# Routed blocks of a mixture-of-experts layer: six small buffers instead of two and three, an earlier condition on the x load, one expert's weights in three parts

## The chip, the cores and the metric

The kernel is one program on one core of a Trainium2 chip. The metric is device time in microseconds (us), from one launch to its end; smaller is better. Three runs of the kernel before gave a median of 691.91 us (690.4 to 694.44). The engines named below are TensorE (PE, matmuls), VectorE (DVE), ScalarE (ACT), GpSimd (POOL, here the issuer of indirect DMAs) and SyncE (SP, here the issuer of all other DMAs).

## The reference

The input x has 16 sequences of 128 tokens and 256 channels. Three residual layers follow each other, the last being a mixture of experts with 8 routed experts (two per token) and 2 shared ones, each with an inner width of 640.

```python
x = x + attn(layernorm(x), ...)                  # RWKV-like time mix and channel mix
x = x + wkv(w, u, layernorm(x), ctx)             # a scan over time
x = x + ffn(layernorm(x), w_router, wg, wu, wd, sg, su, sd)

# ffn, per token xt:
scores = sigmoid(xt @ w_router.T)
topk_w, topk_i = top_k(scores, 2);  topk_w /= sum(topk_w)
gate = silu(einsum('th,eih->tei', xt, wg));  up = einsum('th,eih->tei', xt, wu)
out  = sum over the token's two experts of topk_w * (gate * up) @ wd
out += the same with the shared experts sg, su, sd for every token
```

## The kernel before

The program has two parts. **The first part** takes the sequences in eight items of two sequences each and carries each item through the two attention-like layers, the router and the two shared experts. It also splits the weights of the eight routed experts into a high and a low half-precision part (raw, pair, pairs), stores these pairs to memory and loads them back as W, and it scatters every token, twice, into the tensor `rows`, sorted by expert. Each engine has its own long list of steps written out by hand, such as `c_kk(0)(3)`, and the table BANK says which PSUM bank each step of PE uses. Between the engines only semaphores order the work.

**The second part** is what the change is about. The scattered rows stand in 39 blocks of 128 rows; a block belongs to one expert. Block b goes through these steps:

- SP, `load_x`: reads the row number of the block, loads the 128 rows transposed into `m_x` (2 buffers), and loads the two ends of each row (weight and token number) into `m_ends` (2 buffers).
- PE, `gate_up`: 18 matmuls from `m_x` in three chunks (gate, up, and the rest of both). Of each group of six blocks, the first also reads three expert numbers into registers behind its first chunk, four others read one.
- ACT and DVE: silu and product into `m_h`, then its high and low part into `m_parts`. DVE also adds the row ends into `m_sum` (3 buffers) and makes the row numbers of the output, `m_to` (3 buffers).
- SP, `turn_h`: transposes `m_parts` into `m_hT` (2 buffers) by DMA.
- PE, `down`: 15 matmuls from `m_hT`, two blocks late: the order on PE is gate_up of b, down of b-2, gate_up of b+1, and so on.
- DVE, `take_y`: scales the result by `m_sum` into `m_y` (3 buffers).
- POOL, `add_to_out`: an indirect DMA that adds `m_y` to the rows of `out` that `m_to` names. Since two blocks may hit the same row, each add waits until the add before it has landed (semaphore acc_out).

On DVE the order in block b is: the two products into `m_h`, `m_sum` of b (`row_ends_of`), `m_to` of b, `m_y` of b-2, the low half of `m_parts` of b. With three buffers for `m_sum`, `m_to` and `m_y`, `row_ends_of` holds the wait for the add of block b-3; and `load_x` of block b+2 holds a wait for `m_sum` of block b, since the two buffers of `m_ends` must have been read. The 39 blocks are three single ones, then loops of six.

SP is one queue in order. Ahead of the blocks it loads the pairs of the eight experts into W; the last load (line 295, expert 7, 1,920 KB) stands behind the x loads of blocks 0 and 1 and ahead of that of block 2.

Of the kernel before, what the change touches and what calls it, by code (L numbers as in the profile page):

```python
# [19 lines left out]
P = 128  # L20
# [35 lines left out]
BANK = dict(t_k=(0, 1, 0, 2, 1, 0, 2, 2), t_v=(1, 2, 2, 2, 1, 0, 2, 1), t_r=(2, 0, 1, 2, 1, 1, 1, 1),  # L56
            c_kk0=(2, 3, 3, 3, 3, 2, 2, 3), c_kk1=(0, 1, 1, 1, 1, 0, 1, 1), c_cr=(1, 0, 1, 0, 3, 2, 3, 3),
            c_kk2=(2, 3, 3, 2, 1, 0, 0, 0), c_kk3=(0, 2, 3, 0, 0, 2, 1, 2), d_lg=(2, 3, 1, 0, 0, 2, 3, 2),
            e_g0=(2, 1, 3, 3, 3, 3, 0, 3), e_u0=(0, 2, 1, 0, 3, 3, 3, 2), e_g1=(2, 2, 3, 3, 0, 2, 2, 0),
            e_g2=(1, 3, 2, 3, 3, 0, 0, 3), e_u1=(0, 2, 3, 1, 1, 2, 2, 0), e_g3=(3, 2, 1, 2, 3, 3, 0, 1),  # L60
            e_u2=(1, 1, 0, 0, 2, 0, 3, 2), e_u3=(0, 3, 2, 1, 1, 2, 0, 1), e_g4=(3, 3, 3, 3, 0, 1, 2, 3),
            e_u4=(0, 1, 1, 2, 2, 0, 3, 3), r_prefix=(3, 1, 0, 2))

VECS = ["ln1_g", "ln1_b", "ln2_g", "ln2_b", "tm_mk", "tm_mv", "tm_mr", "cm_mk", "cm_mr", "tm_first", "w", "u"]
SEMS = """waited_dve waited_pool waited_sp consts router_in x_in xres_in ctx_in memset ident neg_first pool_consts zero_cols w_row mixes
# [11 lines left out]
def build(nc, x, ctx, vecs, attn_w, expert_w, router_w, out):  # L77
    with ExitStack() as held:
# [3 lines left out]
        for n in ("b_in", "b_ends", "b_hT", "shared_x"):  # L82
            S[n] = [held.enter_context(nc.semaphore(f"{n}{k}")) for k in range(2)]
# [59 lines left out]
        with ExitStack() as staging:  # L143
# [9 lines left out]
        kept("rest_of_staging", [P, rest_of_staging // 4])  # L153
# [83 lines left out]
        def _(sp):  # L237
# [47 lines left out]
            def load_weights(e):  # L285
                for j in range(PIECES):
                    sp.wait_ge(S["pair_out"][j], 16 * (e + 1))
                if e < over_t:
                    sp.wait_ge(S["t_x1"], ITEMS)
                elif e < over_c:  # L290
                    sp.wait_ge(S["c_x2"], ITEMS)
                else:
                    sp.wait_ge(S["d_xf"], ITEMS)
                    sp.wait_ge(S["d_x3"], ITEMS)
                sp.dma_start(W[:, e], pairs_dram[:, :, e * EXPERT_COLS:(e + 1) * EXPERT_COLS]).then_inc(S["b_weights"][e == E_R - 1], 16)

            def load_x(b, k):
# [4 lines left out]
                sp.dma_start(M["ends"][k][:], row_ends[bass.ds(at * P, P)]).then_inc(S["b_ends"][k], 16)  # L302
# [26 lines left out]
            load_residual_x(0); load_attention(2); load_attention(1); load_raw(0)(0); load_ctx(0); zero_rows(1)(0)  # L329
            zero_rows(7)(0); zero_rows(2)(0); zero_rows(6)(0); zero_rows(3)(0); zero_rows(0)(0); zero_rows(4)(0); zero_rows(5)(0)  # L330
            load_raw(1)(1); load_raw(2)(0); zero_rows(1)(1); load_residual_x(1); zero_rows(7)(1); load_x_item(2); zero_rows(2)(1)
            zero_rows(6)(1); zero_rows(3)(1); zero_rows(0)(1); zero_rows(4)(1); zero_rows(5)(1); zero_rows(1)(2); load_raw(0)(1)
            zero_rows(7)(2); load_raw(3)(1); zero_rows(2)(2); zero_rows(6)(2); zero_rows(3)(2); load_x_item(3); zero_rows(0)(2)
            zero_rows(4)(2); zero_rows(5)(2); zero_rows(1)(3); load_residual_x(2); zero_rows(7)(3); zero_rows(2)(3)
            zero_rows(6)(3); zero_rows(3)(3); zero_rows(0)(3); zero_rows(4)(3); zero_rows(5)(3); load_ctx(1); load_x_item(4)
            load_raw(1)(2); load_raw(2)(1); load_residual_x(3); turn_shared_x(0); load_x_item(5); load_raw(3)(2); store_pair(1)(2)
            load_raw(0)(2); load_ctx(2); load_raw(2)(2); store_pair(0)(2); load_raw(1)(3); store_pair(3)(2); load_residual_x(4)
            turn_shared_x(1); load_raw(0)(3); store_pair(2)(2); load_ctx(3); load_x_item(6); store_base(0); load_residual_x(5)
            load_raw(2)(3); store_pair(0)(3); load_raw(3)(3); store_pair(1)(3); turn_shared_x(2); load_raw(0)(4); store_pair(2)(3)
            load_ctx(4); load_x_item(7); load_raw(1)(4); store_pair(3)(3); store_base(1); load_raw(3)(4); store_pair(1)(4)  # L340
            load_raw(2)(4); store_pair(0)(4); load_raw(1)(5); store_pair(3)(4); load_residual_x(6); turn_shared_x(3)
            load_raw(3)(5); store_pair(1)(5); load_ctx(5); store_base(2); load_raw(1)(6); store_pair(3)(5); load_residual_x(7)
            load_raw(0)(5); store_pair(2)(4); turn_shared_x(4); load_weights(0); load_weights(1); load_raw(3)(6); store_pair(1)(6)
            store_base(3); load_ctx(6); load_raw(2)(5); store_pair(0)(5); load_raw(1)(7); store_pair(3)(6); load_raw(0)(6)
            store_pair(2)(5); turn_shared_x(5); load_raw(3)(7); store_pair(1)(7); load_raw(2)(6); store_pair(0)(6); load_raw(1)(8)
            store_pair(3)(7); load_ctx(7); load_raw(0)(7); store_pair(2)(6); store_base(4); load_raw(3)(8); store_pair(1)(8)
            load_raw(2)(7); store_pair(0)(7); load_weights(2); load_weights(3); load_weights(4); load_raw(0)(8); store_pair(2)(7)
            turn_shared_x(6); load_raw(1)(9); store_pair(3)(8); store_base(5); load_raw(2)(8); store_pair(0)(8); load_raw(3)(9)
            store_pair(1)(9); load_raw(0)(9); store_pair(2)(8); load_weights(5); turn_shared_x(7); load_weights(6)
            store_pair(3)(9); load_raw(2)(9); store_pair(0)(9); store_base(6); store_pair(2)(9); first_x(); load_weights(7)  # L350
            store_base(7)
            for b in range(GROUPS_FROM):
                load_x(b + 2, b % 2)
                turn_h(b, b % 2)
            with sp.Fori(0, GROUPS - 1) as group:
                for k in range(UNROLL):
                    b = group * UNROLL + GROUPS_FROM + k
                    load_x(b + 2, (GROUPS_FROM + k) % 2)
                    turn_h(b, (GROUPS_FROM + k) % 2)
            for b in range(BLOCKS - UNROLL, BLOCKS):  # L360
                if b + 2 < BLOCKS:
                    load_x(b + 2, b % 2)
# [4 lines left out]
        def _(pool):  # L367
# [30 lines left out]
            def rsqrt(mv, r, chain, ready, i):  # L398
                g.tensor_scalar(r[:, 0, :], mv[:, :, 1], EPS, 1.0, ALU.add, ALU.mult).then_inc(chain, 1)
                g.tensor_scalar(r[:, 2, :], mv[:, :, 0], -1.0, 0.0, ALU.mult, ALU.add).then_inc(chain, 1)  # L400
                pool.wait_ge(chain, i * 3 + 2)
                g.tensor_tensor(r[:, 1, :], r[:, 0, :], mhalf[:], ALU.pow).then_inc(chain, 1)
                pool.wait_ge(chain, i * 3 + 3)
                g.tensor_tensor(r[:, 2, :], r[:, 2, :], r[:, 1, :], ALU.mult).then_inc(ready, 1)

            def t_rs(i):
                pool.wait_ge(S["t_mv"], i + 1)
                after(pool, S["t_xn"], i)
                r, mv, chain = F["r"], F["mv"], S["t_rs_chain"]
                g.tensor_scalar(r[:, 0, :], mv[:, :, 1], EPS, 1.0, ALU.add, ALU.mult).then_inc(chain, 1)  # L410
# [941 lines left out]
```

## Time and profile before

| | us |
|---|---|
| median of 3 runs | 691.91 (690.4 to 694.44) |
| the profiled execution, own time | 693.17 |
| its span, first to last instruction | 691.4 |
| PE busy | 591.4 (86%) |
| DVE busy | 420.0 (61%) |
| ACT busy | 379.4 (55%) |
| POOL busy | 181.5 (26%) |
| first matmul of the blocks | at 434.3 |

The share of busy time is an average over two different parts. The profile's chain of waits follows the work back from the last instruction, each time to what released it; the view of waits says what ended an engine's idle time; the view of a tile gives the durations of the instructions that touch it and the time from a DMA's issue to its landing. L1020 is line 1020 of the kernel. "SPq" and "POOLq" are instructions of an engine's queue, such as the issue of a DMA. "issue" is time in which an engine waited for nothing that the profile shows.

### The profile page before, as it was taken

The numbers are of one execution on the slowest core, as the hardware profiler recorded it, in microseconds if no ns is written. First come the engines' busy times: TensorE is split into PE (matmuls) and PEld (weight loads), VectorE is DVE, ScalarE is ACT, GpSimd is POOL, SyncE is SP. The second block draws the span as 40 slices with busy tenths as digits, with TensorE's granted clock in tenths as the row PEclk, the third lists the DMA queues.
The fourth block names the chain that finished last, engine by engine and source line by source line (L and its number), as shares of the span: only waits on it lengthen the run. The fifth ranks groups of instructions, "written<-read, shape, count | busy, mean of one in ns | idle before, by whom it ended". The sixth has DMA issues, their size and how long they took to land.

```text
span 691.4 us, 12766 instructions
## 1 busy us (share of the span) xinstructions
PE 591.4 (86%) x3815; PEld 457.1 (66%) x3816; DVE 420.0 (61%) x821; ACT 379.4 (55%) x646; POOL 181.5 (26%) x257
## 2 busy tenths in 40 slices
PE   1599789999999998999897989698898889898971
PEld 1477568788888887888686768355455545554641
DVE  3453876889888887787996977234444433344430
ACT  5687978877898886876947453132232222222220
POOL 3212433032703234012231004012222222222222
PEclk9999889999999999999999799899999999999995
DMA  6999523271362623386499795846566666645653
GB/s 219 403 397 349 216 72 91 61 183 46 92 189 91 201 97 113 89 302 201 140 303 394 200 318 182 177 83 92 92 102 102 98 104 103 103 77 102 104 88 42
DMA packets 125471, 110.91 MB, mean 160 GB/s; under 512 B 95472, under 2 KB 108656, under 8 KB 125040
## 3 DMA queue, kind: packets, MB, share of 16 engines
q1 hardware_dynamic: 118272, 100.85, 50.7%
q0 software_dynamic: 7152, 9.44, 8.4%
q8 instruction: 28, 0.46, 0.3%
q14 instruction: 19, 0.16, 0.1%
HBM read 45.19 MB, written 45.09 MB: 131 GB/s over the span
## 4 chain that ended last, share of the span: by engine, by line
PE 49%; DMA 25%; issue 9%; DVE 7%; ACT 6%; SPq 1%; POOL 1%; POOLq 1%; DVEq 0%; ACTq 0%
DMA out<-m_y,m_to 21%; PE psum L1197 14%; PE psum L1102 12%; PE psum L1095 12%; PE psum L1223 6%; DVE m_y L1020 2%; PE psum L1089 2%; DMA xs<-xrow 2%; DMA m_x<-rows 1%; DVE m_to L1001 1%; PE psum L1231 1%; SPq L253 1%; DVE m_sum L999 1%; PE psum L1233 1%; PE psum L1232 1%
## 5 line engine op out<-in xcount | busy, mean ns | idle before, releaser
L1197 PE MATMUL psum<-xs,Ws 128*128 128x256 f16 x960 | 117.3, 280 | 4.6 <-ACT g_sg L629 2.1
L466 POOL DMA_INDIRECT out<-m_y,m_to x39 | 60.6, 1555 | 198.7 <-DVE m_y L1020 191.9
L1231 PE MATMUL psum<-W,m_x 128*128 x234 | 82.8, 354 | 33.3 <-issue 16.8
L1197 PEld LDWEIGHTS psum<-xs,Ws 128*128 128x128 f16 x960 | 95.8, 100 | 21.5 <-issue 2.9
L1233 PE MATMUL psum<-W,m_x 128*128 x234 | 82.4, 352 | 0.0
L1232 PE MATMUL psum<-W,m_x 128*128 x234 | 82.3, 352 | 0.0
L1231 PEld LDWEIGHTS psum<-W,m_x 128*128 128x128 f16 x234 | 23.2, 99 | 68.4 <-issue 52.7
L655 ACT ACTIVATE m_sg<-psum 128x512 f32<-128x512 f32 x39 | 23.3, 597 | 73.5 <-PE psum L1233 73.5
L999 DVE TENSOR_TENSOR m_sum<-m_ends 128x2 f32<-128x2 f32 x39 | 6.3, 160 | 93.9 <-DMA out<-m_y,m_to 93.9
L1095 PE MATMUL psum<-c_mk_,aw_c 128*128 128x256 f32 x256 | 60.4, 381 | 2.0 <-DVE g_h L977 1.2
L1231 PE MATMUL psum<-W,m_hT 128*128 x195 | 54.3, 279 | 7.5 <-DMA m_hT<-m_parts 7.5
L1102 PE MATMUL psum<-aw_c,c_st_ 128*128 128x256 f32 x256 | 59.8, 389 | 0.7 <-ACT c_st_ L565 0.7
L1223 PE MATMUL psum<-Ws,g_hi 128*128 128x256 f16 x320 | 56.5, 280 | 4.2 <-DVE g_lo L985 4.2
L456 POOL DMA_INDIRECT rows<-xrow,r_ix x32 | 38.7, 1211 | 63.9 <-DVE xrow L939 46.9
L1232 PE MATMUL psum<-W,m_hT 128*128 x195 | 54.3, 278 | 0.0
L1233 PE MATMUL psum<-W,m_hT 128*128 x195 | 54.2, 278 | 0.0
L1102 PEld LDWEIGHTS psum<-aw_c,c_st_ 128*128 128x128 f32 x256 | 49.1, 196 | 7.7 <-ACT c_st_ L565 1.1
L1095 PEld LDWEIGHTS psum<-c_mk_,aw_c 128*128 128x128 f32 x256 | 47.1, 190 | 9.3 <-issue 3.3
L657 ACT ACTIVATE m_sg<-psum 128x128 f32<-128x128 f32 x39 | 10.8, 277 | 75.9 <-PE psum L1233 75.9
L1010 DVE TENSOR_TENSOR m_h<-m_sg,psum 128x512 f32<-128x512 f32 x39 | 26.8, 688 | 34.5 <-PE psum L1233 28.9
L1223 PE MATMUL psum<-Ws,g_lo 128*128 128x256 f16 x160 | 44.8, 280 | 0.0
L663 ACT ACTIVATE m_parts<-m_h 128x640 f16<-128x640 f32 x39 | 28.7, 736 | 25.7 <-DVE m_h L1012 25.7
(213 smaller groups left out, 1220.9 us busy)
## 6 DMA issues: line engine op xcount, KB each, us to landing
raw<-expert_w SPq DMA_DIRECT2D x40, 480.0 KB, 4.2
rows<-zeros SPq DMA_DIRECT2D x32, 544.0 KB, 11.7
pairs<-pair SPq DMA_DIRECT2D x32, 480.0 KB, 4.9
W<-pairs SPq DMA_DIRECT2D x8, 1920.0 KB, 9.7
xin<-x SPq DMA_DIRECT2D x8, 256.0 KB, 3.5
xres<-x SPq DMA_DIRECT2D x8, 256.0 KB, 4.4
ctxin<-ctx SPq DMA_DIRECT2D x8, 256.0 KB, 4.2
out<-x SPq DMA_DIRECT2D x8, 256.0 KB, 4.1
```

The lines of the kernel that those rows point to most:

```text
L456: g.indirect_dma_start(out=row_steps, out_offset=bass.IndirectOffsetOnAxis(ap=R["ix"][q % 2][:, j, m:m + 1], axis=0), in_=sent[:, m, j * E ...
L466: g.indirect_dma_start(out=out, out_offset=bass.IndirectOffsetOnAxis(ap=M["to"][third][:], axis=0), in_=M["y"][third][:], in_offset=None, ...
L655: act_fn(M["sg"][:, 0:512], pG[k], ACT.Silu).then_inc(S["b_silu"], 1)
L663: act_fn(M["parts"][k][:, 0, :], M["h"][:], ACT.Identity).then_inc(S["b_hhi"], 1)
L1010: v.tensor_tensor(M["h"][:, 0:512], M["sg"][:, 0:512], pU[k], ALU.mult).then_inc(S["b_h"], 1)
L1095: last = pe.matmul(ps[:, m * TOK:(m + 1) * TOK], w[:, c, o * P:(o + 1) * P], src[:, c, :], start=(c == 0), stop=(c == HC - 1))
L1102: last = pe.matmul(ps[:, n * H:(n + 1) * H], src[:, c, n * P:(n + 1) * P], w[:, c, :], start=(c == 0), stop=(c == inputs - 1))
L1197: last = pe.matmul(ps[:, m * TOK:(m + 1) * TOK], Ws[:, s, part, at:at + P], x_part[c], start=(c == 0 and part == 0 and x_part is high), st ...
L1223: last = pe.matmul(pE[:, n * H:(n + 1) * H], h[u % 2][:, a], Ws[:, s, part, at:at + H], start=(p == 0 and m == 0 and n == 0 and h is G["hi ...
L1231: pe.matmul(ps, x_of(0, c), w_of(0, c), start=(c == 0), stop=False)
L1232: pe.matmul(ps, x_of(0, c), w_of(1, c), start=False, stop=False)
L1233: last = pe.matmul(ps, x_of(1, c), w_of(0, c), start=False, stop=(c == inputs - 1))
```

## The change

The second part: `m_ends`, `m_sum` and `m_to` get six buffers each, with one landing semaphore for each buffer of `m_ends`. `row_ends_of` of block b then waits for the add and the `m_y` of block b-6, and the wait for the add that frees `m_y` (still three buffers) moves into `take_y`. `load_x` of block b+2 waits for the matmuls of gate_up of b, and for `m_sum` of b-4 only. On DVE the first nine blocks, not three, stand outside the loop. The load of expert 7 becomes three loads of 640 KB, each behind one of the x loads of blocks 2, 3 and 4; it counts on a semaphore that PE waits for before block 15, as before.

The first part: the lists of all five engines and the table BANK are written in another order, with the same steps; POOL's helper for a reciprocal square root counts its semaphore itself. The whole rest of the arithmetic stays.

```diff
-BANK = dict(t_k=(0, 1, 0, 2, 1, 0, 2, 2), t_v=(1, 2, 2, 2, 1, 0, 2, 1), t_r=(2, 0, 1, 2, 1, 1, 1, 1),
+BANK = dict(t_k=(0, 1, 1, 2, 1, 3, 2, 3), t_v=(1, 2, 2, 2, 0, 0, 2, 3), t_r=(2, 0, 0, 1, 3, 3, 0, 1),
...
+        S["b_ends"] = [held.enter_context(nc.semaphore(f"b_ends{k}")) for k in range(UNROLL)]
...
-            ends=[kept(f"m_ends{k}", [P, 2, 2]) for k in range(2)], sum=[kept(f"m_sum{k}", [P, 2]) for k in range(3)],
-            to=[kept(f"m_to{k}", [P, 1], U32) for k in range(3)])
+            ends=[kept(f"m_ends{k}", [P, 2, 2]) for k in range(UNROLL)], sum=[kept(f"m_sum{k}", [P, 2]) for k in range(UNROLL)],
+            to=[kept(f"m_to{k}", [P, 1], U32) for k in range(UNROLL)])
...
+            def load_last_expert(part):
+                if part == 0:
...
+                n = EXPERT_COLS // GROUPS_FROM
+                at = (E_R - 1) * EXPERT_COLS + part * n
+                sp.dma_start(W[:, E_R - 1, :, part * n:(part + 1) * n], pairs_dram[:, :, at:at + n]).then_inc(S["b_weights"][1], 16)
+
+            def load_x(b, at6):
+                k = at6 % 2
                 if not isinstance(b, int) or b >= 2:
-                    wait_apart(sp, (S["b_gu"], (b - 1) * 3), (S["b_sum"], b - 1))
+                    wait_apart(sp, (S["b_gu"], (b - 1) * 3))
+                if not isinstance(b, int) or b >= UNROLL:
+                    wait_apart(sp, (S["b_sum"], b - UNROLL + 1))
...
-            store_pair(3)(9); load_raw(2)(9); store_pair(0)(9); store_base(6); store_pair(2)(9); first_x(); load_weights(7)
-            store_base(7)
+            load_raw(2)(9); store_pair(0)(9); store_base(6); store_pair(3)(9); store_pair(2)(9); first_x(); store_base(7)
             for b in range(GROUPS_FROM):
-                load_x(b + 2, b % 2)
+                load_x(b + 2, (b + 2) % UNROLL)
+                load_last_expert(b)
                 turn_h(b, b % 2)
...
-            def row_ends_of(b, k, third):
-                n = 16 * (b // 2 + 1) if isinstance(b, int) else 8 * (b - k) + 16
-                dve.wait_ge(S["b_ends"][k], n)
-                if not isinstance(b, int) or b > 2:
-                    dve.wait_ge(S["acc_out"], (b - 2) * 16)
-                    dve.wait_ge(S["b_y"], b - 2)
+            def row_ends_of(b, at6, round_of_buffers):
+                dve.wait_ge(S["b_ends"][at6], 16 * round_of_buffers + 16)
+                if not isinstance(b, int) or b >= UNROLL:
+                    dve.wait_ge(S["b_y"], b - UNROLL + 1)
+                    dve.wait_ge(S["acc_out"], (b - UNROLL + 1) * 16)
...
-            def take_y(b, k, third):
+            def take_y(b, at6):
+                if not isinstance(b, int) or b > 2:
+                    dve.wait_ge(S["acc_out"], (b - 2) * 16)
                 dve.wait_ge(S["b_down"], b + 1)
...
-            pe.wait_ge(S["b_weights"][1], 16)
+            pe.wait_ge(S["b_weights"][1], 16 * GROUPS_FROM)
```

DVE, one block inside the loop, before; what an instruction waits for stands in brackets.

```order
L1012 TENSOR_TENSOR m_h<-m_sg,psum 128x128 [waits b_silu]
L995 ISA
L997 ISA [waits b_ends1]
L999 TENSOR_TENSOR m_sum<-m_ends 128x2 [waits b_y,acc_out]
L225 REGISTER_ALU
L1001 ISA [waits b_sum]
L1001 SCALAR_TENSOR_TENSOR m_to<-m_sum,block_ok,block_spare 128x1
L1020 TENSOR_SCALAR m_y<-psum,m_sum 128x256 [waits b_down]
L1016 TENSOR_TENSOR m_parts<-m_h,m_parts 128x640 [waits b_hhi]
```

DVE, the same place now. Here acc_out at L1013 counts to block b-6, and at L1035 to block b-5.

```order
L1026 TENSOR_TENSOR m_h<-m_sg,psum 128x128 [waits b_silu]
L1009 ISA
L1011 REGISTER_ALU [waits b_ends3]
L1012 REGISTER_ALU [waits b_y]
L1013 TENSOR_TENSOR m_sum<-m_ends 128x2 [waits acc_out]
L227 REGISTER_ALU
L1015 ISA [waits b_sum]
L1015 SCALAR_TENSOR_TENSOR m_to<-m_sum,block_ok,block_spare 128x1
L1034 ISA
L1035 REGISTER_ALU [waits acc_out]
L1036 TENSOR_SCALAR m_y<-psum,m_sum 128x256 [waits b_down]
L1030 TENSOR_TENSOR m_parts<-m_h,m_parts 128x640 [waits b_hhi]
```

The instructions that compute are the same and stand in the same order; the wait for an add has moved and looks two blocks further back.

SP, behind the x loads of blocks 0 and 1, before: the load of expert 7, the store of the last item's base, the loads of block 2, the transpose of block 0.

```order
L295 DMA W<-pairs 128x2x3840 [waits pair_out3,d_xf,pair_out2,d_x3,pair_out1,pair_out0]
L283 DMA out<-x_1 128x512 [waits e_base]
L300 TENSOR_LOAD block_rows [waits b_gu,b_sum]
L301 DMA_TRANSPOSE m_x<-rows 128x4x128
L302 DMA m_ends<-rows 128x2x2
L309 DMA_TRANSPOSE m_hT<-m_parts 128x10x128 [waits b_hlo]
```

SP, the same place now.

```order
L285 DMA out<-x_1 128x512 [waits e_base]
L315 TENSOR_LOAD block_rows [waits b_gu]
L316 DMA_TRANSPOSE m_x<-rows 128x4x128
L317 DMA m_ends<-rows 128x2x2
L307 DMA W<-pairs 128x2x1280 [waits pair_out3,d_xf,pair_out2,d_x3,pair_out1,pair_out0]
L324 DMA_TRANSPOSE m_hT<-m_parts 128x10x128 [waits b_hlo]
```

The first third of expert 7 now stands behind the x load of block 2 and ahead of the transpose of block 0, and the other two thirds stand likewise one and two blocks later; the x load has lost its wait for `m_sum`.

## Rows read from the trace of the kernel before

**Rows 1.** The page's chain that ended last, by line, share of the span.

```profile
DMA out<-m_y,m_to 21%; PE psum L1197 14%; PE psum L1102 12%; PE psum L1095 12%; PE psum L1223 6%; DVE m_y L1020 2%; PE psum L1089 2%; DMA xs<-xrow 2%; DMA m_x<-rows 1%; DVE m_to L1001 1%; PE psum L1231 1%; SPq L253 1%; DVE m_sum L999 1%; PE psum L1233 1%; PE psum L1232 1%
```

**Rows 2.** Stretches: length, PE, PEld, DVE, ACT, POOL busy, granted clock, DMA share, GB/s.

```profile
34.00:434.00 400.00, 372.64 (x2488) 320.20 (x2487) 310.16 (x541) 296.89 (x493) 110.62 (x176) 0.96 0.57 188
...
455.00:681.00 226.00, 191.62 (x1213) 119.62 (x1212) 88.20 (x219) 57.98 (x108) 59.08 (x38) 0.97 0.60 96
```

**Rows 3.** Chain of waits through one block: start us, length us, what.

```profile
510.85 3.86 DMA out<-m_y,m_to
...
515.37 0.41 DVE m_y L1020
...
516.71 3.81 DMA out<-m_y,m_to
```

**Rows 4.** The same chain at the end, the last two blocks.

```profile
673.87 4.50 DMA out<-m_y,m_to
...
679.16 3.78 DMA out<-m_y,m_to
```

**Rows 5.** Waits of PE, 434 to 681 us: us in total, times, longest.

```profile
PE psum L1231 <- issue: 16.8, 18, 2.2
PE psum L1231 <- DMA m_x<-rows: 15.5, 15, 5.7
PE psum L1231 <- DMA m_hT<-m_parts: 7.5, 4, 4.9
```

**Rows 6.** Waits of SP's queue, 450 to 680 us.

```profile
SPq L226 <- DVE m_sum L999: 49.5, 35, 3.2
```

**Rows 7.** Timeline of PE: start, length, instruction; blocks 0, 1, then later places.

```profile
434.34 0.39 PE L1231 MATMUL psum<-W,m_x 128*128 x1 [0.97 <-issue]
...
437.60 0.38 PE L1231 MATMUL psum<-W,m_x 128*128 x1
...
528.06 0.39 PE L1231 MATMUL psum<-W,m_x 128*128 x1 [2.06 <-issue]
...
547.73 0.27 PE L1231 MATMUL psum<-W,m_hT 128*128 x1
...
549.37 0.38 PE L1231 MATMUL psum<-W,m_x 128*128 x1
```

**Rows 8.** Tile m_y: ns min/median/max, first and last start; landing of its adds.

```profile
L1020 DVE TENSOR_SCALAR m_y<-psum,m_sum x39: 475/478/484, 453.9 to 680.8; 128x256 f32<-128x256 f32 x39
L466 POOL DMA_INDIRECT out<-m_y,m_to x39: 1552/1552/1609, 455.2 to 683.7; - x39
...
DMA to landing us min/median/max: 3.8/3.9/5.2
```

**Rows 9.** Timeline of DVE, SP and PE around blocks 0 to 2.

```profile
439.20 0.83 DVE L1016 TENSOR_TENSOR m_parts<-m_h,m_parts 128x640 f16<-128x640 f32 x1 [0.36 <-ACT m_parts L663]
439.28 1.35 SPq L301 DMA_TRANSPOSE m_x<-rows  x1
...
446.69 0.61 PE L1231 MATMUL psum<-W,m_x 128*128 x1 [5.68 <-DMA m_x<-rows]
```

**Rows 10.** Tile m_x, 455 to 680 us: landing of its loads.

```profile
DMA to landing us min/median/max: 2.6/2.7/4.5
```

**Rows 11.** Tile m_hT, 455 to 660 us: landing of its transposes.

```profile
DMA to landing us min/median/max: 3.9/4.1/4.7
```

**Rows 12.** Timeline of DVE and POOL in one block.

```profile
545.76 0.81 DVE L1016 TENSOR_TENSOR m_parts<-m_h,m_parts 128x640 f16<-128x640 f32 x1
...
546.80 1.55 POOL L466 DMA_INDIRECT out<-m_y,m_to  x1 [4.62 <-DVE m_y L1020]
```

**Rows 13.** POOL's scatters of the first part: ns min/median/max, first and last start.

```profile
L456 POOL DMA_INDIRECT rows<-xrow,r_ix x32: 956/1029/2046, 169.5 to 425.0; - x32
```

**Rows 14.** Timeline of POOL, the slowest of these scatters.

```profile
252.03 2.05 POOL L456 DMA_INDIRECT rows<-xrow,r_ix  x1 [15.47 <-DVE xrow L939]
```

**Rows 15.** Timeline of DVE beside it.

```profile
251.98 1.12 DVE L754 TENSOR_TENSOR pair<-raw,pair 128x960 f16<-128x960 f32 x1
```

More of the change, by code:

```diff
@@ L396, in constants, with then, rsqrt @@
                 iota(counts[:, 0, :], [[CAPACITY, E_R]])
[L398 to L403, printed above, removed]
+            steps = {}
+            def then(chain, op):
+                op.then_inc(S[chain], 1)
+                steps[chain] = steps.get(chain, 0) + 1
+            def rsqrt(mv, r, chain, ready):
+                then(chain, g.tensor_scalar(r[:, 0, :], mv[:, :, 1], EPS, 1.0, ALU.add, ALU.mult))
+                then(chain, g.tensor_scalar(r[:, 2, :], mv[:, :, 0], -1.0, 0.0, ALU.mult, ALU.add))
+                pool.wait_ge(S[chain], steps[chain])
+                then(chain, g.tensor_tensor(r[:, 1, :], r[:, 0, :], mhalf[:], ALU.pow))
+                pool.wait_ge(S[chain], steps[chain])
                 g.tensor_tensor(r[:, 2, :], r[:, 2, :], r[:, 1, :], ALU.mult).then_inc(ready, 1)
@@ L1055, in _ @@
-            e_base(6); r_w(3); blocks_of_experts(); e_h(0)(7); e_h(1)(7); e_lo(0)(7); e_h(2)(7); e_lo(1)(7); p_lo(2)(9)
-            e_lo(2)(7); e_h(3)(7); e_lo(3)(7); e_h(4)(7); e_lo(4)(7); e_base(7)
-            for b in range(GROUPS_FROM):
+            p_lo(0)(1); t_mix("k")(3); d_rden(0); c_z(1); d_y(0); c_x2(1); d_x3(0); d_stats(1); d_st4(0); t_stats(4)
+            t_mix("v")(3); t_mix("r")(3); c_xs(2); c_mix("k")(2); t_a(3); t_wkv(3); c_mix("r")(2); d_low(0); t_g(3); r_nl(0)
+            d_o(1); t_x1(3); d_dl(1); c_stats(3); p_lo(1)(2); p_lo(2)(1); t_stats(5); d_ev(1); d_sq(1); d_sp(1); e_h(0)(0)
@@ L1058, in _ @@
+            e_h(4)(6); r_w(3); e_lo(4)(6); blocks_of_experts(); e_base(6); e_h(0)(7); p_lo(3)(9); e_lo(0)(7); e_h(1)(7)
+            p_lo(2)(9); e_lo(1)(7); e_h(2)(7); e_lo(2)(7); e_h(3)(7); e_lo(3)(7); e_h(4)(7); e_lo(4)(7); e_base(7)
+            for b in range(GROUPS_FROM + UNROLL):
                 gate(b, b % 2)
-                row_ends_of(b, b % 2, b % 3)
+                row_ends_of(b, b % UNROLL, b // UNROLL)
                 if b >= 2:
-                    take_y(b - 2, b % 2, (b - 2) % 3)
+                    take_y(b - 2, (b - 2) % UNROLL)
@@ L1062, in _ @@
                 h_low(b, b % 2)
-            with dve.Fori(0, GROUPS) as group:
+            with dve.Fori(1, GROUPS) as group:
                 for j in range(UNROLL):
-                    b = group * UNROLL + GROUPS_FROM + j
-                    k, third = (GROUPS_FROM + j) % 2, (GROUPS_FROM + j) % 3
-                    gate(b, k)
-                    row_ends_of(b, k, third)
-                    take_y(b - 2, k, (third + 1) % 3)
-                    h_low(b, k)
+                    b, at6 = group * UNROLL + GROUPS_FROM + j, (GROUPS_FROM + j) % UNROLL
+                    gate(b, at6 % 2)
+                    row_ends_of(b, at6, group + (GROUPS_FROM + j) // UNROLL)
+                    take_y(b - 2, (at6 - 2) % UNROLL)
+                    h_low(b, at6 % 2)
```

277 lines of the change are left out of this document (136 added, 141 removed).

## The prediction

> **What bounds the kernel now.** Read the chain of waits first. Its largest entry is the adds to out, 21% of the span [rows 1]; the PE lines below it belong almost wholly to the first part. So there are two kernels in one, and the view of stretches separates them: from 34 to 434 us PE is busy 372.6 of 400 us, while in the blocks, from 455 to 681 us, it is busy 191.6 of 226 and the DMA engines 0.60 [rows 2]. Then follow the chain through one block [rows 3]: an add takes 3.86 us to land, at 514.71; DVE had been waiting for that with m_sum, goes on to m_to and m_y (end 515.78), and POOL issues the next add at 516.71. Period 5.86 us: 3.86 of add, 1.07 of DVE, 0.93 of POOL. From the first add at 455.2 to the last at 683.7 [rows 8] there are 38 periods, 6.01 on average. PE isn't the bound there. Its waits from 434 to 681 us are 16.8 us of "issue" (the register reads), 15.5 for m_x and 7.5 for m_hT [rows 5]. The wait for m_x hangs on the same chain: SP's queue was held 49.5 us by m_sum in front of x loads [rows 6], and m_sum was held by the add.
>
> **The change, part by part.**
>
> *DVE out of the add chain.* m_sum of b now asks for the add of b-6, and m_y of b-2 for that of b-5; while one add is in flight, the last one landed is about b-4, so neither waits as long as POOL is no more than a block or two behind. The period of the chain is then the add and POOL's share alone. The trace of before shows this once, at the end, where m_y was early: 673.87 + 4.50 = 678.37, next add at 679.16, so 0.79 [rows 4]. With the median landing of 3.9 [rows 8] the period is 4.69; 38 of them are 178 us, against 228.5 now. That is what the chain gives up; it isn't the gain, because PE is next.
>
> *What PE needs.* Gate_up of block 0 to that of block 1 is 437.60 - 434.34 = 3.26 us; a down is 549.37 - 547.73 = 1.64 [rows 7]. Together 4.90, and 39 blocks make 191.1. From the first matmul at 434.3 to the last m_y at 680.8 are 246.5 us. Of these 191.1 are the matmuls, 16.8 issue, 23.0 waits for m_x and m_hT, and the rest, 15.6, is matmuls at the lower of the two clock levels (mean grant 0.97 [rows 2]) and the run-out of matmuls in front of each gap, which counts as busy.
> Issue stays: the first block of each of six groups stands still 2.06 us for its three reads [rows 7], 12.4 in all. The other 4.4 belong to single reads behind a wait; a PE that comes straight from a down has run its queue ahead, so I keep 1 (bounds 0 and 4.4). Of the 15.6 I keep 10 (bounds 5 and 15.6): fewer gaps, but the start and the end still have theirs.
>
> *The x load and the transpose of h.* Block b+2 is asked for when gate_up of b is done, not when m_sum of b is. From there PE has down, gate_up, down ahead of it, 1.64 + 3.26 + 1.64 = 6.5 us. A load lands in 2.7 us, 4.5 at most [rows 10]; that fits. SP is in order, so turn_h of b-1 stands in front of that load and waits for m_parts of b-1. In block 0, with nothing else to wait for, m_parts ended at 440.03 [rows 9], 2.4 us after gate_up (437.60 [rows 7]); with m_y, 0.48 [rows 8], in front it is 2.9. PE's pace being 4.90, m_parts of b-1 is thus there 2.0 us before the load is asked for. And m_hT needs 2.9 + 4.1 (4.7 at most) [rows 11] = 7.0 to 7.6 of the 9.8 us that two gate_ups and two downs take until its own down. So I cost both waits, 23.0 us, at nothing but the start. Without that cover they stay, which is the second rival.
>
> *Expert 7 in thirds.* In front of x of block 2 stood the whole 1,920 KB: the load issued at 439.28 let PE go on at 446.69, 7.4 us later, of which PE waited 5.7 [rows 9]. Now x of block 2 is ahead of the first third, but each third stands ahead of an m_hT. The bytes are the same and the start has little slack: bounds 0 and 10, and I take 6, next to the 5.7. Hence no gain here.
>
> *The rest.* Three waits more per block on DVE's queue, busy 88 of 226 us [rows 2], are covered. The new order of the first part has the same instructions. PE stands idle 400 - 372.6 = 27.4 us there [rows 2], and that is the most a better order could take away; a worse one has no row that limits it. I take 0, and 12 on either side, not quite half of that idle time.
>
> *Sum.* 434.3 + 191.1 + 13.4 (issue) + 10 (clock and run-outs) + 6 (start) = 654.8 for the last m_y. Then m_y 0.48, POOL 0.93, and from the last add to the end of the span 691.4 - 683.7 = 7.7: together 9.1 (before it was 10.6, since the last add also waited for the one ahead of it). Span 663.9. The profiled execution took 693.17 for a span of 691.4, and the median of the runs is 1.3 below it, so median is span + 0.5: **664 us**, 28 less, 4%.
>
> **Rivals.**
>
> *A, the add chain stays the bound, at a longer period.* Until now POOL's issue of 1.55 us always came after m_parts: L1016 ends at 546.57, the issue starts at 546.80 [rows 12], and all 39 issues took between 1552 and 1609 ns [rows 8]. Freed from m_y, an issue can start under m_parts. Such meetings cost something in the first part: the scatters take 956 to 2046 ns [rows 13], and the slowest, at 252.03 [rows 14], began under a 1.12 us subtraction of the same kind (f32 less f16 into f16) [rows 15]. One m_parts, 0.81, in each period makes 4.69 + 0.81 = 5.50. With the first add at about 451 (434.3, three gate_ups and a down, 3 for the start, 1.6 for m_y and POOL): 451 + 38 x 5.50 + 7.7 = 667.7, so 668. Against it: where PE sets the pace, POOL waits for m_y again and keeps clear of m_parts. [...]
>
> *B, the wait moves to the transposes on SP's queue.* x 2.7 and m_hT 4.1 make 6.8 us per block if one follows the other; now they overlap by 0.8 to fit in 6.0. If SP's order lets them overlap no more, the 23.0 us of PE's waits and the 15.6 remain, and only the tail (1.5) and some of the start go: 688. For it: SP issues everything in order. Against it: the DMA engines are busy 0.60 of the stretch [rows 2], 3.6 us per block, and SP was held by m_sum, not by its own work [rows 6].
>
> *C, slower: adds and transposes collide.* The adds now run denser, beside x loads that start earlier. If landing rises from 3.9 to 5.5, the period is 6.29, and 451 + 38 x 6.29 + 7.7 = 698. It decides from 5.2 on (5.2 + 0.79 is the old period). For it: an add has taken 5.2 once. Against it: 3.9 in the median is already with both transposes in flight, and the last adds, with none, took 3.78 and 3.8 [rows 4, 8].
> The Trainium skill, DMA: Bandwidth & Descriptors, "Queues, rings and completion order", says that each DMA engine takes turns between the queues that have work, packet by packet, so that adds and transposes would slow each other down. The 0.1 us between 3.8 and 3.9 is what this case shows of it.
>
> **How the numbers follow.** My forecast 0.65 (650 to 678 by the bounds of issue, clock, start and first part), A 0.15 (around 668, the first part's 12 on either side), B 0.10 (676 to 692), C 0.03, and 0.07 for a better first part, or a PE that loses nothing (below 650). A measurement of this kernel tells 0.5%, 3.5 us, from no change. Faster: 0.65 + 0.15 + 0.07 and over half of B, 0.93. Same: the rest of B, 0.04. Slower: C, 0.03. The range from 650 to 682 leaves out 0.07 below and about 0.10 above.
>
> **What would show it.** Right: no waits of m_sum for an add; adds 4.7 us apart where they are late, else at PE's pace of 5.3 to 5.5; waits of PE for m_x and m_hT below 10 us from the first block on; the first matmul of the blocks within 12 us of 434. For A: POOL issues of 2 us and more, and m_y waiting for an add. For B: PE waits for m_x or m_hT of 20 us or more, with SP's queue held by m_parts. For C: adds of 5 us in the median. I am wrong if the blocks' pace stays near 6, or if the first part moves by more than 12 us.

## The result, and the profile after

The changed kernel takes 652.9 us (median of four runs, 650.6 to 654.2), the kernel before 693.2 in the same session: a ratio of 0.942, with an interval of 0.937 to 0.947. Forecast were 664 us, with a range from 650 to 682. The gain is 40 us where 28 were expected. One run further down, 660.3 us of the kernel whose x load waits for m_sum, is left out of its median and ratio, as it was over 1.5% slower than the fastest of its kernel.

The profiled run took 650.57 us for a span of 648.8. The chain that ended last on its page:

```profile
DMA out<-m_y,m_to 20%; PE psum L1212 13%; PE psum L1117 13%; PE psum L1110 12%; PE psum L1238 6%; PE psum L1104 2%; DMA xs<-xrow 2%; PE psum L1246 2%; PE psum L1248 2%; PE psum L1247 2%; DMA m_hT<-m_parts 1%; SPq L255 1%; PE psum L1186 1%; 
```

The adds lead as they did in [rows 1], but m_y, m_to and m_sum no longer stand in the list: DVE is out of the chain. The stretches, with the columns of [rows 2]:

```profile
34.00:425.00 391.00, 365.38 (x2476) 316.62 (x2474) 308.39 (x540) 296.69 (x492) 109.82 (x176) 0.97 0.56 191
455.00:640.00 185.00, 172.54 (x1160) 113.38 (x1157) 87.15 (x208) 54.98 (x103) 55.92 (x36) 0.99 0.73 114
```

In the blocks PE is now busy 172.5 of 185 us (93%, before 85%), at a granted clock of 0.99 where it was 0.97, and the DMA engines are at 0.73 instead of 0.60. The chain through three blocks, to be held against [rows 3]:

```profile
500.75 3.90 DMA out<-m_y,m_to
504.65 0.02 issue
504.67 0.02 POOLq L228
504.69 0.52 issue
505.21 0.04 POOLq L475
505.25 0.19 issue
505.44 4.05 DMA out<-m_y,m_to
...
510.27 4.74 DMA out<-m_y,m_to
```

Between a landing and the next add stands only POOL's own 0.79 us. So the adds still follow one another without a gap: every add from the ninth on is issued 0.79 to 0.80 us behind the landing of the one before it. What PE waits for in the blocks (425 to 640 us; total, times, longest), as in [rows 5]:

```profile
PE psum L1246 <- issue: 10.3, 9, 1.8
PE psum L1246 <- DMA m_hT<-m_parts: 5.6, 3, 3.0
PE psum L1246 <- DMA m_x<-rows: 0.4, 1, 0.4
```

The waits for x have gone from 15.5 us to 0.4. SP's queue, which m_sum had held for 49.5 us [rows 6], is held by other things now, and briefly (425 to 640 us):

```profile
SPq L228 <- DVE m_parts L1030: 6.4, 2, 3.4
SPq L228 <- PE psum L1248: 5.9, 8, 3.3
```

And the tile m_y with its adds, which answers to [rows 8]:

```profile
L1036 DVE TENSOR_SCALAR m_y<-psum,m_sum x39: 483/484/486, 442.2 to 637.0; 128x256 f32<-128x256 f32 x39
L481 POOL DMA_INDIRECT out<-m_y,m_to x39: 1553/1553/1611, 443.5 to 641.1; - x39
its engine sat idle before it (us, times) until:
  DMA out<-m_y,m_to: 117.5, 36
  DVE m_y L1036: 50.1, 6
...
  DVE m_y L1036: 1.8, 3
DMA to landing us min/median/max: 3.6/4.2/5.1
```

POOL stood idle 117.5 us until an add landed, 36 times, and 50.1 until an m_y was there. The lowest of the waits, 1.8 us, is DVE's own: m_y was held by an add only three times. An add lands in 4.2 us in the median, against 3.9 before. From the second add (451.78) to the last (641.13) are 37 periods of 5.12 us.

### The profile page after: what moved, and what is told of

Same layout as the page of the kernel before. It is cut to its first block, busy times and chain, and to the rows that moved or that the text cites. A ratio compares the mean times of both kernels' runs of the same rounds, so it can differ in the third digit from the quotient of the medians.

```text
span 648.8 us, 12761 instructions
## 1 busy us (share of the span) xinstructions
PE 572.7 (88%) x3815; PEld 452.8 (70%) x3816; DVE 421.5 (65%) x821; ACT 379.5 (58%) x646; POOL 180.8 (28%) x257
## 4 chain that ended last, share of the span: by engine, by line
PE 51%; DMA 24%; issue 8%; DVE 5%; ACT 5%; SPq 3%; POOL 2%; POOLq 1%; ACTq 0%; DVEq 0%
DMA out<-m_y,m_to 20%; PE psum L1212 13%; PE psum L1117 13%; PE psum L1110 12%; PE psum L1238 6%; PE psum L1104 2%; DMA xs<-xrow 2%; PE psum L1246 2%; PE psum L1248 2%; PE psum L1247 2%; DMA m_hT<-m_parts 1%; SPq L255 1%; PE psum L1186 1%; DMA xin<-x 1%; SPq L316 1%
## 5 line engine op out<-in xcount | busy, mean ns | idle before, releaser
L1212 PE MATMUL psum<-xs,Ws 128*128 128x256 f16 x960 | 114.5, 275 | 11.3 <-DMA xs<-xrow 6.3
L1212 PEld LDWEIGHTS psum<-xs,Ws 128*128 128x128 f16 x960 | 94.3, 99 | 25.9 <-issue 7.4
L1246 PE MATMUL psum<-W,m_x 128*128 x234 | 80.5, 344 | 10.7 <-issue 10.3
L1247 PE MATMUL psum<-W,m_x 128*128 x234 | 80.4, 344 | 0.0
L1248 PE MATMUL psum<-W,m_x 128*128 x234 | 80.4, 344 | 0.0
L1246 PE MATMUL psum<-W,m_hT 128*128 x195 | 53.6, 275 | 5.7 <-DMA m_hT<-m_parts 5.6
L1238 PE MATMUL psum<-Ws,g_hi 128*128 128x256 f16 x320 | 54.4, 273 | 1.0 <-DVE g_lo L1000 1.0
L1248 PE MATMUL psum<-W,m_hT 128*128 x195 | 53.7, 275 | 0.0
L1247 PE MATMUL psum<-W,m_hT 128*128 x195 | 53.6, 275 | 0.0
L644 ACT ACTIVATE g_sg<-psum 128x512 f32<-128x512 f32 x40 | 24.0, 600 | 24.6 <-PE psum L1212 19.5
```

The source lines that it names most:

```text
L644: act_fn(G["sg"][u % 2][:], ring[BANK[f"e_g{p}"][i]], ACT.Silu).then_inc(S["e_silu"], 1)
L1212: last = pe.matmul(ps[:, m * TOK:(m + 1) * TOK], Ws[:, s, part, at:at + P], x_part[c], start=(c == 0 and part == 0 and x_part is high), st ...
L1238: last = pe.matmul(pE[:, n * H:(n + 1) * H], h[u % 2][:, a], Ws[:, s, part, at:at + H], start=(p == 0 and m == 0 and n == 0 and h is G["hi ...
L1246: pe.matmul(ps, x_of(0, c), w_of(0, c), start=(c == 0), stop=False)
L1247: pe.matmul(ps, x_of(0, c), w_of(1, c), start=False, stop=False)
L1248: last = pe.matmul(ps, x_of(1, c), w_of(0, c), start=False, stop=(c == inputs - 1))
```

## The experiments

Each kernel was run against the kernel before on the same chip; the table gives the medians, and the ratio to before with its interval. The kernels come from several sessions and chips, in which the kernel before had medians from 690.4 to 693.2, so 3 us between kernels of different sessions tell nothing.

| kernel | us | ratio |
|---|---|---|
| changed kernel | 652.9 | 0.942 (0.937 to 0.947) |
| old order of the first part | 658.1 | 0.951 (0.946 to 0.956) |
| new order of the first part alone | 683.6 | 0.988 (0.984 to 0.993) |
| both old waits back | 680.2 | 0.983 (0.979 to 0.988) |
| m_sum waits for the add of b-3 | 705.5 | 1.022 (1.017 to 1.026) |
| x load waits for m_sum | 653.8 | 0.943 (0.935 to 0.950) |
| small transposes | 646.8 | 0.935 (0.929 to 0.941) |
| reads spread | 650.8 | 0.942 (0.937 to 0.946) |
| expert 7 whole | 650.1 | 0.940 (0.935 to 0.945) |
| old wait of m_sum, late transposes | 688.5 | 0.995 (0.992 to 0.998) |
| late transposes | 666.0 | 0.964 (0.961 to 0.967) |
| late transposes, reads spread | 660.6 | 0.956 (0.953 to 0.960) |
| reads spread, expert 7 in sixths | 652.9 | 0.943 (0.938 to 0.947) |

**What the order of the first part gave.** In the first kernel the orders and BANK of before stand in the changed kernel; in the second, the new ones in the kernel before. One line of the many, in the first:

```diff
-            c_kk(0)(1); d_turn(0); c_kk(1)(1); c_kk(2)(1); c_cr(1); c_kk(3)(1); t_o(2); t_turn(3); ...
+            c_kk(0)(1); d_turn(0); c_kk(1)(1); c_cr(1); c_kk(2)(1); c_kk(3)(1); t_o(2); t_turn(3); ...
```

> The order of the first part and its banks as before, the second part as changed. Theory: the first part's new order gave 6.7 us (first matmul of the blocks at 434.3 instead of 427.7), the rest of the gain is the blocks'. Span 648.8 + 6.7 = 655.5, ratio to before 0.949, and the stretch from the first block matmul to the end as long as in the changed kernel (221 us, within 2). Rival: the order of the first part gave most of the gain (blocks then start in a better state, above all at the full clock): 670 or more, and the stretch of the blocks 10 us longer.

> The new order of the first part and its banks, the second part as before (expert 7 in one piece, three buffers, the old waits). Theory: 691.4 - 6.7 = 684.7 of span, ratio 0.990, adds again 5.9 to 6.0 us apart, m_sum waiting for them. Rival (the first part gave most): 670 or less.

The two agree. With the old order the time is 5 us above the changed kernel, and their intervals just meet; with the new order alone it is 8 below before. In the profiles the first block matmul comes at 434.5 us with the old order and at 425.5 with the new one; the stretch of the blocks, from that matmul to the end, is 222.4 us in the first, as in the changed kernel (221.2). The rival, that the first part had given most of the gain, falls.

The profile of the second kernel fits less well. It is its fastest run, 675.7 us against the median of 683.6, and its blocks took 248.5 us from the first block matmul to the end, where the same second part took 257.0 in the profile of before. PE waited 10.9 us for x there instead of 15.5, at most 2.6 at a time instead of 5.7. So the new order may also help the start of the blocks; how much of that is in the median isn't shown.

The size is blurred. Over the twelve profiles with the new order, whose first parts are the same program, the first block matmul comes between 425.5 and 432.7 us, at 429.3 in the mean; the two with the old order have 434.3 and 434.5. So the medians give the order 5 to 8 us, and the 6.7 between the two first profiles is inside that.

**Which of the two waits counted.** First m_sum waits for the add of b-3 again:

```diff
-                if not isinstance(b, int) or b >= UNROLL:
-                    dve.wait_ge(S["b_y"], b - UNROLL + 1)
-                    dve.wait_ge(S["acc_out"], (b - UNROLL + 1) * 16)
+                if not isinstance(b, int) or b > 2:
+                    dve.wait_ge(S["acc_out"], (b - 2) * 16)
+                    dve.wait_ge(S["b_y"], b - 2)
```

> The changed kernel, but m_sum waits for the add of three blocks before, as it did; six buffers, the x condition and the thirds stay. Theory: DVE is back in the chain of the adds; the period rises from 5.12 by m_sum, m_to, m_y and their gaps, about 0.8 to 1.0, so 38 x 0.9 = 34 us: span near 683, ratio 0.985, SP's x loads not held by m_sum (it asks for the m_sum of four blocks before). Rival one: the new condition of the x load gave the gain, then this edit costs under 8 us. Rival two: the thirds of expert 7 gave it, then the same.

Then, besides, the x load waits for m_sum of b-2:

```diff
-                if not isinstance(b, int) or b >= UNROLL:
-                    wait_apart(sp, (S["b_sum"], b - UNROLL + 1))
+                if not isinstance(b, int) or b >= 2:
+                    wait_apart(sp, (S["b_sum"], b - 1))
```

> As the run with m_sum waiting for the add of three blocks before, and the x load waits for the m_sum of two blocks before again. Theory: PE then also waits for x as before, but these waits lie beside the chain of adds, so 0 to 5 us more than with the first edit alone: span 683 to 688, ratio 0.985 to 0.995. Rival (the x condition is what counts): 25 us or more above the run with the first edit alone.

And the second edit without the first:

> The changed kernel, but the x load also waits for the m_sum of two blocks before, as it did; m_sum itself stays free of the adds. Theory: m_sum now ends about 0.55 us behind the gate_up that the load waits for anyway (block 12: 496.31 against 495.74), so the load comes at most 0.6 us later and PE's queue has some 2 us of slack: span within 2 us of 648.8, ratio 0.94 to 0.945. Rival (an x load that starts early is itself a loss, since in the run with m_sum waiting alone it made the adds land 0.7 us later): adds land in 3.9 instead of 4.2 and the span falls by 3 us or more. Second rival (the x condition gave part of the gain): 5 us or more above 648.8.

The direction of the first was right and its size wrong: 705, slower than before. With both waits the time is 680, and with the x wait alone 654, 1 above the changed kernel and inside its interval. So freeing m_sum is worth 26 us with the old x condition (680 to 654). Freeing the x load costs 25 us while m_sum waits (680 to 705) and gives next to nothing once it doesn't. Of the 40 us, then, 5 to 8 are the order's and some 26 come from m_sum. What is left, 3 between the second kernel and the one with both waits and 1 for the x load, isn't clear of the noise. The tile m_y with m_sum waiting alone, and below it with both waits, shows how:

```profile
  DVE m_y L1036: 210.6, 37
...
  DVE m_sum L1013: 117.9, 33
...
DMA to landing us min/median/max: 3.5/4.6/5.1
```

```profile
  DVE m_y L1036: 193.1, 37
...
  DVE m_sum L1013: 79.0, 32
...
DMA to landing us min/median/max: 3.6/3.9/5.3
```

In both POOL waits for m_y and m_sum for the add, as before the change. But an add lands in 4.6 us in the first and 3.9 in the second, and the period grows by as much (medians 6.62 and 5.90). The timelines (start, length) have the reason that I then tested. With m_sum waiting alone the transpose and the add are issued in the same moment:

```profile
477.19 1.37 SPq L324 DMA_TRANSPOSE m_hT<-m_parts  x1
```

```profile
477.22 1.55 POOL L481 DMA_INDIRECT out<-m_y,m_to  x1 [5.02 <-DVE m_y L1036]
```

This is no accident of one block. Both hang on the same m_y: DVE goes from m_y to m_parts, which SP's queue waits for (62.0 us in all), and POOL issues the add 0.94 us behind the end of m_y. Over all blocks but the first and the last few the two issues lie 0.05 us apart or less.

```profile
476.20 0.82 DVE L1030 TENSOR_TENSOR m_parts<-m_h,m_parts 128x640 f16<-128x640 f32 x1
```

```profile
SPq L228 <- DVE m_parts L1030: 62.0, 35, 5.2
```

With both waits, SP has an x load to issue first, because that load had waited for m_sum, and the transpose follows 1.2 us behind the add (1.1 in the median):

```profile
469.00 1.22 SPq L316 DMA_TRANSPOSE m_x<-rows  x1
470.40 0.43 SPq L317 DMA_DIRECT2D m_ends<-rows  x1
471.05 1.35 SPq L324 DMA_TRANSPOSE m_hT<-m_parts  x1
```

```profile
469.82 1.55 POOL L481 DMA_INDIRECT out<-m_y,m_to  x1 [4.30 <-DVE m_y L1036]
```

The changed kernel has both phases in one trace. Six of the seven adds from block 7 on whose transpose was issued 0.7 to 1.8 us ahead of them landed in 3.7 to 3.9 us, the seventh in 4.6; the three whose transpose was issued between 0.01 us ahead and 0.6 behind took 4.7 to 5.1; the others, 0.2 to 0.6 ahead, took 4.0 to 5.1. One of each, the transpose and then the add with its time to landing:

```profile
540.20 1.36 SPq L324 DMA_TRANSPOSE m_hT<-m_parts  x1
```

```profile
541.46 3.79 DMA out<-m_y,m_to
```

```profile
576.18 1.35 SPq L324 DMA_TRANSPOSE m_hT<-m_parts  x1
```

```profile
576.10 4.68 DMA out<-m_y,m_to
```

**Is it the transposes?** If so, holding the transpose back until POOL has issued the add must win back most of the 25 us:

```diff
+                    waits.append((S["b_issued"], b - 1))
...
                                      in_=M["y"][at6 % 3][:], in_offset=None, compute_op=ALU.add).then_inc(S["acc_out"], 16)
+                g.memset(mhalf[:], -0.5).then_inc(S["b_issued"], 1)
```

> The run in which m_sum waits for the add of three blocks before (705.5, adds 6.5 us apart, landing 4.6), with one thing more: the transpose of m_parts of block b waits until POOL has issued the add of b-2 (a memset of one small tile behind the issue tells it). There the transpose was issued in the same moment as an add (477.19 and 477.22), in the run with both waits 1.2 us behind it, and the add landed in 4.6 against 3.9. Theory (the adds' packets wait behind the transpose that starts with them): landing 3.9 or less again, period 5.8, 0.7 x 38 = 27 us less: 678, ratio 0.98. Rival (the early x loads or the wait of m_sum itself are the reason): landing stays at 4.5 to 4.6 and the time within 5 us of 705.

It won back 17 us (705.5 to 688.5), not 27, and the landing fell to 4.1, not 3.9. SP's queue is now held by the new wait, and PE's waits for m_hT are 24.5 us; they were 32.6 in the kernel without the new wait, so they are not its price:

```profile
PE psum L1248 <- DMA m_hT<-m_parts: 24.5, 21, 3.9
```

```profile
SPq L228 <- POOL mhalf L484: 33.4, 35, 2.0
```

So holding the transposes back is worth 17 of the 25 us. Two things stay open. The edit moves the x loads too, since SP is one queue: from 2.9 us behind the add to 1.2 ahead of it (medians), so this run alone doesn't tell the two loads apart. And the transposes now follow 1.8 us behind the add, later than the 1.1 with both waits, yet the landing is 4.1 and not 3.9; what makes up the other 8 us isn't shown.

The other way is to make the transposes small. From block 2 on this kernel leaves out nine tenths of their bytes, so it does less than the layer asks for:

```diff
-                sp.dma_start_transpose(M["hT"][k][:], M["parts"][k][:].rearrange("p a h -> p (a h)"))...
+                chunks = 2 * IC if isinstance(b, int) and b < 2 else 1
+                sp.dma_start_transpose(M["hT"][k][:, 0:chunks, :], ...[:, 0:chunks * P])...
```

> The changed kernel, but from block 2 on a transpose carries only the first tenth of m_parts (128 of 1280 columns); the rest of m_hT is left from blocks 0 and 1. Theory: the adds' landing of 4.2 us is 3.7 of their own and the rest is the transposes beside them; it falls to 3.7 in the median, the chain of adds runs at 4.5 and PE alone sets the pace (3.41 + 1.64 and its reads); POOL waits for m_y, not for the last add; the tail falls to 9: span near 641, ratio 0.93. Rival (the landing is the adds' own): it stays at 4.1 to 4.2, POOL goes on waiting for adds, and only the start gives 3 to 5 us.

```profile
  DVE m_y L1037: 138.0, 32
  DMA out<-m_y,m_to: 39.9, 32
...
DMA to landing us min/median/max: 3.7/3.8/5.9
```

The landing falls from 4.2 to 3.8, and POOL's idle time changes its name: 138 us for m_y and 40 for adds, where it was 50 and 117.5. PE alone sets the pace, with adds mostly 4.86 to 4.96 us apart. The x loads carry what they did, so the bytes of the transposes are shown to count in the landing. The span (648.9) is no shorter, but its first block matmul came late, at 432.7: from there it is 216.2 us against 221.2. The medians, 646.8 and 652.9, differ by 6, their intervals overlap.

These 5 us are not won on the adds, though. From the first block matmul to the last m_y are 203.6 us against 209.4, and from there to the end 12.6 against 11.8. PE's own waits have shrunk: for m_hT from 5.6 to 4.4, and for its reads from 10.3 to 5.7. Why the reads wait less beside small transposes is open.

```profile
PE psum L1247 <- issue: 5.7, 7, 1.0
```

**What PE's own costs are worth.** The three expert numbers of a group's first block are read apart:

```diff
-                    ahead = [j + 1] * (j < UNROLL - 1) + [-2, -1] * (j == 0)
-                    read = gate_up(at + j, ..., w[j], [at + a for a in ahead])
+                    ahead = [j + 1] * (j < UNROLL - 1)
+                    behind = [-2] * (j == 0)
+                    if j == 1:
+                        ahead, behind = [-1], [2]
+                    read = gate_up(at + j, ..., w[j], [at + a for a in ahead], [at + a for a in behind])
```

> The changed kernel, but the three expert numbers that the first block of each six reads behind its first chunk are read one behind each of three chunks (two in that block, and of the next block's two one more). Theory: PE and the chain of adds are both at 5.0 to 5.1 us per block. The triple reads cost 29.1 - 6 x 3.41 = 8.6 us of PE (gate_up 5.24, 5.43, 4.76, 4.61, 4.88, 4.16); without them PE would be 8 us earlier, but the adds hold: 0 to 3 us less, ratio 0.936 to 0.942. Rival (PE alone is the bound): 7 to 9 us less, 641, ratio 0.930. Second rival (a read costs as much in any place): nothing.

PE's issue falls from 10.3 to 3.2 us, and the time by 2, which is inside the interval:

```profile
PE psum L1246 <- issue: 3.2, 4, 1.6
```

```profile
  DMA out<-m_y,m_to: 123.0, 35
  DVE m_y L1036: 42.8, 4
```

Of the 7.1 us only 3.0 arrive on PE: from the first block matmul to the last m_y are 206.4 us against 209.4. PE's waits for m_hT and x grew by 2.3; the remaining 1.8 no view names, but gate_ups now take up to 3.8 us where most took 3.25. Of the 3.0, behind the last m_y 0.9 is lost again (12.6 us to the end against 11.8), since POOL waits for adds still longer, 123.0 us. So part of the theory held: the adds leave PE little to win. And part of the second rival held, since reads cost in their new places too.

**Expert 7.** It is loaded whole again, at the old place:

```diff
-            load_raw(2)(9); store_pair(0)(9); ... first_x(); store_base(7)
+            load_raw(2)(9); store_pair(0)(9); ... first_x(); load_weights(7); store_base(7)
```

> The changed kernel, but expert 7 is loaded in one piece behind the first two x loads, as before. Theory (of the prediction: the bytes are the same, the thirds give nothing): within 3 us of 648.8. It lands near 434, so x of block 2 is late by 0 to 3 us (in the trace of before 5.7), and the transposes of blocks 0 to 2, which took 5.6 to 7.4 us beside the thirds, take 3.4 to 4: between 4 less and 3 more. Rival (the thirds brought the start): PE waits 5 us or more for x of block 2 and the span is 5 us longer.

650.1 against 652.9, no difference that shows. PE's waits for m_hT fell from 5.6 us to 3.0, and those for x rose from 0.4 to 4.8. The thirds gave nothing that shows, as forecast.

**Looking for a better kernel.** The late transposes in the changed kernel, alone and with the reads spread:

> The changed kernel with that wait: the transpose of block b goes out when the add of b-2 has been issued. Theory: landing falls from 4.2 to 3.8 or 3.9, the chain of adds to 4.7, PE alone sets the pace, 4.90 and its reads, as in the run with small transposes: from the first matmul of the blocks to the end 217 to 219 us against 221; ratio 0.935 to 0.94. Rival (the transposes come too late now, and PE waits for m_hT): m_hT waits of 15 us or more and 5 us or more slower, ratio 0.95.

> As before, with the expert numbers read one behind each chunk too. Theory: with the adds out of the way PE's reads count: the 8.6 us that the triple reads cost come off in full or nearly, 210 to 214 us from the first matmul of the blocks to the end, ratio 0.925 to 0.932. Rival (the chain of adds holds on at 5.0): as the changed kernel, 0.94.

Both lose, by 13 and 8 us. The first came out as its rival said, and slower still, though PE waited 8.8 us for m_hT and not 15; the second lies above what either side expected. The landing is 4.1, hardly better, and a transpose held back takes from the time that PE has until its down and until the next x (m_hT 8.8 us, m_x 7.0 in the first). The last try takes from PE and from the start at once:

```diff
-                n = EXPERT_COLS // GROUPS_FROM
+                n = EXPERT_COLS // UNROLL
...
-            for b in range(GROUPS_FROM):
+            for b in range(GROUPS_FROM + UNROLL):
                 load_x(b + 2, (b + 2) % UNROLL)
-                load_last_expert(b)
+                if b >= GROUPS_FROM:
+                    load_last_expert(b - GROUPS_FROM)
```

> The changed kernel with the expert numbers read one behind each chunk, and expert 7 in six parts behind the x loads of blocks 5 to 10 instead of three behind those of blocks 2 to 4 (it is needed from block 15 at the earliest). Theory: PE and the chain of adds bind together, so an edit of one gives little; this takes from both: the transposes of blocks 0 to 2 land in 3.4 instead of 5.5 to 7.4, so the first add comes 2 us earlier and the first periods are 5 instead of 8, and PE loses its 5.6 us of waits and most of its issue: 214 to 217 us from the first matmul of the blocks to the end against 221, ratio 0.932 to 0.938. Rival (a sixth beside every block's adds only moves the delay): as the changed kernel, 0.94 to 0.945.

As the changed kernel, so the rival again. The start is better, with the second add 5.7 us behind the first instead of 8.25, and the six blocks beside the sixths give it back: up to 7.1 us a period. No kernel that was tried and computes the whole layer beats the changed one by more than the measurement tells.

## Why the prediction was right, and where its terms were off

The mechanism held where the gain comes from. DVE left the chain, m_sum never waited for an add, PE's waits for x ended, and the blocks' pace fell from 6.0 to 5.1 us. It held only in part where it said that the adds are no bound any more. The sum, term by term, against the profiled run (span 648.8, forecast 663.9):

- First block matmul: 434.3 taken, 427.65 measured, 6.7 less. I gave the new order nothing; it gave 5 to 8, within the 12 allowed.
- Matmuls, 39 x 4.90 = 191.1: this stands. A down and the gate_up behind it take 1.63 and 3.25 us, 4.88 together, where PE waits for nothing:

```profile
480.93 0.27 PE L1246 MATMUL psum<-W,m_hT 128*128 x1
...
482.56 0.38 PE L1246 MATMUL psum<-W,m_x 128*128 x1
...
485.81 0.27 PE L1246 MATMUL psum<-W,m_hT 128*128 x1
```

- Issue: 13.4 taken, 10.3 measured. The reads stayed, at most 1.8 us each time instead of 2.06.
- Clock and run-outs: 10 taken, 2.0 left over (637.0 less 427.65, 191.1, 10.3 and 6.0). This is the worst term, off by 8. I kept two thirds of what was there before; but from 455 to 630 us the granted clock is now 1.00, where it was 0.98. That fewer gaps keep the clock up, as I had reasoned, isn't shown: with m_sum waiting alone PE idled 20% of that stretch and was granted 1.00 too, and with both old waits it idled 13% and had 0.96. What decides it stays open.
- Start: 6 taken, 2.9 measured: 2.5 of waits for m_hT and 0.4 for x, all before 455 us. The thirds cost half of what I took.
- Waits for m_hT behind the start: taken at nothing, 3.0 measured. It is a single wait, that of the last block's down, which has no other work in front of it to cover its transpose (630 to 649 us, below). Of the 7.5 us in [rows 5] the longest, 4.9, was this same wait, and I counted it among those that end. That the two terms together make the 6.0 that I took is luck.

```profile
PE psum L1246 <- DMA m_hT<-m_parts: 3.0, 1, 3.0
```

- Tail: 9.1 taken, 11.8 measured. The last m_y started at 637.0 and its add at 641.13, since the add ahead of it was still on its way.

Together 15.1 us less than forecast. The other three runs lie 1.7 to 3.7 us above the profiled one, so the median came out 11 below the forecast, near the lower end of the range.

What the sum didn't see is that last point. I put the chain at 3.9 + 0.79 = 4.69 a block, below PE, and called it not the bound. POOL's 0.79 was right; the landing rose to 4.2, and the adds run at 5.12, level with PE's matmuls and reads ((191.1 + 10.3) / 39 = 5.16). In this kernel that costs the 2.7 us of the tail; it also takes away room, since a faster PE would soon wait for the adds.

Of rival A the headline came in part, since the adds did go on in the chain, at a longer period than 4.69; its cause did not. The longest of the 39 issues took 1611 ns, and none of them lay beside an m_parts. One did in the kernel with the old order of the first part, and neither took longer:

```profile
544.63 1.55 POOL L482 DMA_INDIRECT out<-m_y,m_to  x1 [5.23 <-DVE m_to L1016]
```

```profile
544.89 0.81 DVE L1031 TENSOR_TENSOR m_parts<-m_h,m_parts 128x640 f16<-128x640 f32 x1
```

B did not come, as SP was held by m_parts for 6.4 us in all; both its signs came in the kernel with m_sum waiting alone (62.0 us, and 32.6 of PE waiting for m_hT), but there the adds are the chain. C was given 0.03 as a slowdown of the changed kernel, and that was right for this kernel, but its mechanism is real. It raised the landing by 0.3 here and by 0.7 where m_sum waited, which made that kernel slower than before at a landing of 4.6, below the 5.2 that I had named, because DVE was in that chain as well. The Trainium skill (DMA: Bandwidth & Descriptors, "Queues, rings and completion order") says that an engine serves its queues in turn, a packet at a time. The landings of 3.8, 4.2 and 4.6 agree with that.

## What to carry to other kernels

A serial chain of small transfers is as long as its landing, and that depends on what is issued in the same moment: look at the phase of the other queues in the timeline before freeing them, since an earlier transfer can slow the one that everything waits for. Where two chains are level, speeding up one gives little; the trace says so by the name of what the common engine waits for. And a wait that stands at the very end, where no work is left to cover it, belongs in the sum by itself: look where a view's longest wait lies before calling it covered. And what one pair of profiles says of a stretch is uncertain by the spread that the same stretch shows in other profiles, here several us.

## What was not expected of the hardware

- An indirect add of 128 rows lands in 3.8 us beside transposes of a tenth of the size, in 3.9 with a full transpose 1.1 us behind it, in 4.1 with one 1.8 us behind it, in 4.6 with one issued within 0.05 us of it (medians of four kernels; the x loads lie differently in them too).
- The same first part came to the first block matmul at 425.5 to 432.7 us in twelve profiles. The stretch of the blocks can differ as much with the same second part: 257.0 us in the profile of before and 248.5 with the new order of the first part alone.
- The granted clock of TensorE in the blocks (455 to 630 us) didn't follow its idle time: 1.00 with 168.6 us busy of 175 in the changed kernel, 0.96 with 152.5 and both old waits, and 1.00 again with 140.0 and m_sum waiting alone.

```profile
455.00:630.00 175.00, 168.63 (x1137) 110.90 (x1135) 85.76 (x206) 54.98 (x103) 52.81 (x34) 1.00 0.75 116
```

```profile
455.00:630.00 175.00, 152.51 (x950) 94.97 (x949) 70.60 (x172) 45.98 (x86) 45.02 (x29) 0.96 0.60 98
```

```profile
455.00:630.00 175.00, 139.97 (x906) 86.50 (x904) 64.45 (x161) 40.44 (x80) 40.49 (x27) 1.00 0.57 91
```

The three rows are the stretch in these kernels in that order, with the columns of [rows 2]: the last but two is the grant. A grant below 1.00 is here a mean of both levels, 2.4 and 1.2 GHz. With both old waits the lower one came five times in the stretch, each time behind a single wait of PE of 2.0 to 2.5 us; with m_sum waiting alone PE had waits of up to 2.2 us and the clock stayed up.
- In the changed kernel a gate_up from block 5 on takes 3.25 us, from its first matmul to that of the down behind it, with one register read behind its first chunk as with none, and 4.0 to 5.3 with three. Spread out, the reads let PE's issue fall by 7.1 us, of which 3.0 arrive at the last m_y.
